# 64 experts: down products of expert e-1 placed between the gate-up pairs of expert e, index buffers four deep

### What does this kernel compute?

```python
buf = jnp.zeros((E * C, H), x.dtype).at[slot].set(x[tok]).reshape(E, C, H)   # E=64, C=192, H=512
g = jnp.einsum('ech,emh->ecm', buf, Wg)                                      # M=352
u = jnp.einsum('ech,emh->ecm', buf, Wu)
out = jnp.einsum('ecm,ehm->ech', jax.nn.silu(g) * u, Wd).reshape(E * C, H)
yk = out[slot].reshape(T, K, H)
y = jnp.sum(yk * topk_w[..., None].astype(yk.dtype), axis=1)
```

### Which lines change?

On PE the block of 18 down products goes; each down product of expert e-1 is issued behind one gate-up pair of tiles 0 and 1 of expert e (nine behind each tile, so the last two of a tile's nine stand together). The third tile (96 wide) is computed by three matmuls of 192 columns per slice that all add up in one PSUM region, so its sum needs no copy on ACT and no addition on DVE; silu and product read it from PSUM. The transposes of the next rows stand between tiles 0 and 1. ACT and DVE do the third tile of e-1 and the scaling of e-1 during expert e, split gate-up weights of e+1 and down weights of e in two separate counts, and the order of their work within an expert is new. The index buffers for gather and add become four deep, and SP's loads wait for the gate-up and down parts separately.

```diff
-        gtok = c_("gtok", [HC, 2, 2], U32)
+        gtok = c_("gtok", [HC, 4, 2], U32)
...
+            def keep_x_lo(e, par, m):
+
+                act.wait_ge(s_cgu, 3 * e + m + 1)
+                if not isinstance(e, int) or e > 0:
+                    act.wait_ge(s_cg, 2 * e + m - 1)
+                nc.scalar.activation(xlC[:, m, :, :], PS[:, cbank(par, m), CAP:2 * CAP], ACT.Copy).then_inc(s_cxlc, 1)
+
+            def silu(e, par, m):
+                if m < 2:
+                    act.wait_ge(s_cg, 2 * e + m + 1)
+                    gate = guC[:, m, 0, :]
+                else:
+                    act.wait_ge(s_cgu, 3 * e + 3)
+                    gate = PS[0:MT[2], cbank(par, 2).start, 0:CAP]
+                if not isinstance(e, int) or e > 0:
+                    act.wait_ge(s_cac, 3 * e + m - 2)
+                nc.scalar.activation(suC[0:MT[m], m, :], gate, ACT.Silu).then_inc(s_csu, 1)
+
+            def hi_act(e, par, m):
+                act.wait_ge(s_cac, 3 * e + m + 1)
+                if not isinstance(e, int) or e > 1:
+                    act.wait_ge(s_cd, 2 * (e - 1))
+                nc.scalar.activation(actC[0:MT[m], par, 0, m, :], acC[0:MT[m], m, :], ACT.Copy).then_inc(s_ahi, 1)
+
+            def scaled(e, par, c):
+                if c == 0:
+                    act.wait_ge(s_wc, 2 * (e + 1))
+                    if not isinstance(e, int) or e > 1:
+                        act.wait_ge(s_add, 32 * (e - 1))
+                        act.wait_ge(s_last[par], (e - par) * 8)
+                act.wait_ge(s_cd, 2 * e + c + 1)
+                nc.scalar.activation(ot[:, par, c, :], PS[0:HC, 4 + c, :], ACT.Copy,
+                                     scale=wcol[:, par, c:c + 1]).then_inc(s_ot, 1)
+
+            def stepC(e, par, back, more):
+                if back:
+                    silu(e - 1, 1 - par, 2)
                 if more:
+                    hi_gu(e + 1, 1 - par, 0)
+                if back:
+                    hi_act(e - 1, 1 - par, 2)
                 if more:
+                    for k in range(1, KH):
+                        hi_gu(e + 1, 1 - par, k)
+                keep_x_lo(e, par, 0)
                 if more:
                     hi_x(e + 1, 1 - par, 0)
                     hi_x(e + 1, 1 - par, 1)
+                silu(e, par, 0)
+                hi_d(e, par, 0)
+                hi_act(e, par, 0)
+                hi_d(e, par, 1)
+                hi_d(e, par, 2)
+                keep_x_lo(e, par, 1)
+                if back:
+                    scaled(e - 1, 1 - par, 0)
+                silu(e, par, 1)
+                if back:
+                    scaled(e - 1, 1 - par, 1)
+                hi_act(e, par, 1)
 
...
+            def stepC(e, four, back, more):
+                par = four % 2
+                if back:
+                    gated(e - 1, 1 - par, 2)
                 if more:
+                    lo_gu(e + 1, 1 - par, 0)
+                if back:
+                    lo_act(e - 1, 1 - par, 2)
                 if more:
+                    for k in range(1, KH):
+                        lo_gu(e + 1, 1 - par, k)
+                gu_sum(e, par, 0)
                 if more:
+                gated(e, par, 0)
+                weights_of(e, par, four, not isinstance(e, int) or e < E - 2)
+                lo_d(e, par, 0)
+                lo_act(e, par, 0)
+                lo_d(e, par, 1)
+                lo_d(e, par, 2)
+                gu_sum(e, par, 1)
+                gated(e, par, 1)
+                lo_act(e, par, 1)
...
-            def stepC(e, par, more):
+            def down_product(e, par, n):
+
+                m, c, t = n // 6, n // 3 % 2, n % 3
+                pa, pb = ((0, 0), (0, 1), (1, 0))[t]
+                r = MT[m]
+                if n == 0:
+                    pe.wait_ge(s_wdl, 3 * (e + 1))
+                    if not isinstance(e, int) or e > 0:
+                        pe.wait_ge(s_ot, 2 * e)
+                    else:
+                        pe.wait_ge(s_res, NTOK)
+                if n % 6 == 0:
+                    pe.wait_ge(s_alo, 3 * e + m + 1)
+                ins = mm(PS[0:HC, 4 + c, :], actC[0:r, par, pa, m, c * HC:(c + 1) * HC],
+                         w_part(par, pb, WGU + m * H, H, r), start=(m == 0 and t == 0), stop=(m == 2 and t == 2))
+                if m == 2 and t == 2:
+                    ins.then_inc(s_cd, 1)
+
+            def gate_up_whole(e, par, m, back):
+
+                b0 = cbank(par, m).start
+                if not isinstance(e, int) or e > 0:
+                    if m == 0:
+                        pe.wait_ge(s_cg, 2 * e)
+                    else:
+                        pe.wait_ge(s_cac, 3 * e)
+                for u in range(2):
+                    for k in range(KH):
+                        if m == 0 and u == 0:
+                            pe.wait_ge(s_wgl, KH * e + k + 1)
+                        lo = k * 2 * M + u * M + m * P
+                        mm(PS[:, b0 + u, 0:2 * CAP], w_part(par, 0, lo, P),
+                           xT[:, par, k, :, :].rearrange("p t n -> p (t n)"), start=(k == 0), stop=False)
+                        last = mm(PS[:, b0 + u, 0:CAP], w_part(par, 1, lo, P), xT[:, par, k, 0, :],
+                                  start=False, stop=(k == KH - 1))
+                        if u == 1 and k == KH - 1:
+                            last.then_inc(s_cgu, 1)
+                        if back:
+                            down_product(e - 1, 1 - par, 9 * m + 4 * u + k)
+                if back:
+                    down_product(e - 1, 1 - par, 9 * m + 8)
+
+            def gate_up_rest(e, par):
+
+                b0 = cbank(par, 2).start
+                pe.wait_ge(s_cg, 2 * e + 1)
+                for u in range(2):
+                    for k in range(KH):
+                        lo = k * 2 * M + u * M + 2 * P
+                        for pa, pb in ((0, 0), (0, 1), (1, 0)):
+                            last = mm(PS[0:MT[2], b0 + u, 0:CAP], w_part(par, pa, lo, MT[2]), xT[:, par, k, pb, :],
+                                      start=(k == 0 and pa == pb), stop=(k == KH - 1 and pa == 1))
+                last.then_inc(s_cgu, 1)
+
+            def stepC(e, par, back, more):
                 pe.wait_ge(s_xlo, 2 * (e + 1))
-                for m in range(3):
-                    r = MT[m]
-                    if not isinstance(e, int) or e > 0 or m > 1:
-                        pe.wait_ge(s_cg, 3 * e + m - 1)
-                    b0 = cbank(par, m).start
-
-                    for u in range(2):
-                        for k in range(KH):
-                            if m == 0 and u == 0:
-                                pe.wait_ge(s_wlo, 7 * e + k + 1)
-                            lo = k * 2 * M + u * M + m * P
-                            mm(PS[0:r, b0 + u, 0:2 * CAP], w_part(par, 0, lo, r),
-                               xT[:, par, k, :, :].rearrange("p t n -> p (t n)"), start=(k == 0), stop=False)
-                            last = mm(PS[0:r, b0 + u, 0:CAP], w_part(par, 1, lo, r), xT[:, par, k, 0, :],
-                                      start=False, stop=(k == KH - 1))
-                    last.then_inc(s_cgu, 1)
+                gate_up_whole(e, par, 0, back)
                 if more:
                     turn_x(e + 1, 1 - par)
-                pe.wait_ge(s_wlo, 7 * (e + 1))
-                if not isinstance(e, int) or e > 0:
-                    pe.wait_ge(s_ot, 2 * e)
-                else:
-                    pe.wait_ge(s_res, NTOK)
-
-                def part(c, ms):
-                    for m in ms:
-                        r = MT[m]
-                        for pa, pb in ((0, 0), (0, 1), (1, 0)):
-                            last = mm(PS[0:HC, 4 + c, :], actC[0:r, par, pa, m, c * HC:(c + 1) * HC],
-                                      w_part(par, pb, WGU + m * H, H, r), start=(m == 0 and pa == pb), stop=(m == 2 and pa == 1))
-                    return last
-                for m in range(2):
-                    pe.wait_ge(s_alo, 3 * e + m + 1)
-                    for c in range(2):
-                        part(c, [m])
-                pe.wait_ge(s_alo, 3 * e + 3)
-                for c in range(2):
-                    part(c, [2]).then_inc(s_cd, 1)
+                gate_up_whole(e, par, 1, back)
+                gate_up_rest(e, par)
             pe.wait_ge(s_acB, 6 * NGRP)
             pe.wait_ge(s_ovTc, 4)
-            stepC(0, 0, True)
-            stepC(1, 1, True)
+            stepC(0, 0, False, True)
+            stepC(1, 1, True, True)
             with pe.Fori(0, E // 2 - 2) as it:
-                stepC(2 * it + 2, 0, True)
-                stepC(2 * it + 3, 1, True)
-            stepC(E - 2, 0, True)
-            stepC(E - 1, 1, False)
+                stepC(2 * it + 2, 0, True, True)
+                stepC(2 * it + 3, 1, True, True)
+            stepC(E - 2, 0, True, True)
+            stepC(E - 1, 1, True, False)
+            for n in range(18):
```

(164 more changed lines are left out.)

31 lines of the change are left out of this document (16 added, 15 removed).

### What does the profiler show before the change?

The page is one execution under the profiler, slowest core; times in us unless marked ns, Lnnn a source line. Parts: engine busy times, 40 slices in busy tenths (PEclk is TensorE's granted clock), DMA queues, the critical chain, the costliest instruction groups (busy, mean ns, idle before and its releaser), DMA issues.

```text
span 1183.6 us, 25353 instructions
## 1 busy us (share of the span) xinstructions
PE 1125.7 (95%) x7109; PEld 988.3 (84%) x7110; DVE 870.8 (74%) x1943; ACT 739.1 (62%) x1507; POOL 499.6 (42%) x457
## 2 busy tenths in 40 slices
PE   4999979999999799999999999999999999999992
PEld 4788866899999788898888889888888988888881
DVE  7687753875333488888888888888888888888861
ACT  3222243223222388888888888888888888888861
POOL 4445310007777444443444434343444435344423
PEclk9999989999999899999999999999999999999996
DMA  4453251114444388888888888888888888888838
GB/s 175 139 196 125 97 194 42 55 54 135 134 145 127 91 266 255 251 269 242 270 255 266 256 251 265 246 270 256 263 258 260 259 249 273 248 271 257 261 50 142
DMA packets 70558, 240.14 MB, mean 203 GB/s; under 512 B 13407, under 2 KB 15583, under 8 KB 61630
## 3 DMA queue, kind: packets, MB, share of 16 engines
q1 hardware_dynamic: 38494, 169.73, 42.8%
q0 software_dynamic: 32032, 70.01, 23.8%
HBM read 193.39 MB, written 48.46 MB: 204 GB/s over the span
## 4 chain that ended last, share of the span: by engine, by line
PE 80%; POOL 9%; issue 4%; DVE 3%; DMA 2%; ACT 1%; POOLq 0%; SPq 0%; DVEq 0%; ACTq 0%
PE PS L1562 25%; PE PS L1579 23%; PE PS L1564 12%; POOL slot_token L534 7%; PE PS L1304 4%; PE PS L1306 4%; PE PS L1305 4%; PE PS L1505 4%; PE PS L1452 2%; PE PS L1410 1%; PE PS L1334 1%; PE PS L1361 1%; DMA rows<-x_rows 1%; PE PS L1402 1%; POOL out L579 1%
## 5 line engine op out<-in xcount | busy, mean ns | idle before, releaser
L1562 PE MATMUL PS<-xT,parts 128*128 128x384 f32 (+1 forms) x1536 | 434.4, 354 | 1.8 <-DVE xT L1215 1.8
L1564 PE MATMUL PS<-xT,parts 128*128 128x192 f32 (+1 forms) x1536 | 387.0, 252 | 0.0
L561 POOL DMA_INDIRECT out<-ot,tokc x128 | 186.2, 1454 | 383.4 <-ACT ot L746 349.7
L1210 DVE TENSOR_TENSOR parts<-raw,parts 128x704 fp32r<-128x704 f32 (+2 forms) x448 | 337.1, 798 | 1.7
L685 ACT ACTIVATE parts<-raw 128x704 fp32r<-128x704 f32 (+2 forms) x448 | 299.8, 711 | 0.0
L1562 PEld LDWEIGHTS PS<-xT,parts 128*128 128x128 f32 (+1 forms) x1536 | 275.6, 179 | 12.9 <-issue 2.0
L1564 PEld LDWEIGHTS PS<-xT,parts 128*128 128x128 f32 (+1 forms) x1536 | 279.5, 182 | 2.8
L1579 PE MATMUL PS<-parts,actC 128*96 128x512 f32 (+1 forms) x1152 | 281.3, 397 | 0.0
L1579 PEld LDWEIGHTS PS<-parts,actC 128*96 128x96 f32 (+1 forms) x1152 | 181.3, 162 | 72.4 <-DVE actC L1252 0.5
L546 POOL DMA_INDIRECT xg<-token_rows,gtok x128 | 136.9, 1070 | 51.6 <-issue 38.4
L534 POOL DMA_INDIRECT slot_token<-tok_id,slot_of x96 | 95.9, 999 | 136.7 <-DVE slot_of L1122 107.7
(11 more groups left out here) (213 smaller groups left out, 1479.6 us busy)
## 6 DMA issues: line engine op xcount, KB each, us to landing
raw<-wgu SPq DMA_DIRECT2D x64, 1408.0 KB
raw<-wdA SPq DMA_DIRECT2D x64, 512.0 KB, 6.5
raw<-wdB SPq DMA_DIRECT2D x64, 192.0 KB, 7.6
xrow<-x_rows SPq DMA_DIRECT2D x8, 1024.0 KB, 6.5
token_rows<-rows SPq DMA_DIRECT2D x4, 1152.0 KB
raw<-ctxT SPq DMA_DIRECT2D x4, 1024.0 KB, 9.9
out<-xrow SPq DMA_DIRECT2D x8, 512.0 KB, 2.9
out<-fb POOLq DMA_DIRECT2D x8, 512.0 KB, 12.6
```

The costliest lines, as they stand in the source:

```text
L561: pool.indirect_dma_start(out, bass.IndirectOffsetOnAxis(ap=tokc[:, par, c:c + 1], axis=0), ot[:, par, c, :], None, bounds_check=T - 1, oo ...
L1210: v.tensor_tensor(w_part(par, 1, lo, n, r), raw[0:r, par * WE + lo:par * WE + lo + n], w_part(par, 0, lo, n, r).bitcast(F32), ALU.subtract ...
L1562: mm(PS[0:r, b0 + u, 0:2 * CAP], w_part(par, 0, lo, r), xT[:, par, k, :, :].rearrange("p t n -> p (t n)"), start=(k == 0), stop=False)
L1564: last = mm(PS[0:r, b0 + u, 0:CAP], w_part(par, 1, lo, r), xT[:, par, k, 0, :], start=False, stop=(k == KH - 1))
```

### How fast was the old version?

| what | value |
|---|---|
| time, median of three runs | 1185.44 us (1185.02 to 1185.91) |
| the profiled execution, its time and its span | 1185.32 us, 1183.6 us |
| PE busy, of the span | 1125.7 us (95%) |
| DVE, ACT, POOL busy | 870.8, 739.1, 499.6 us |
| chain that ended last, PE's share | 80% |
| in it: gate-up 384 columns (L1562), down (L1579), gate-up 192 columns (L1564) | 25%, 23%, 12% |
| mean of one silu on 128 x 192 (L713) | 365 ns |

### What was expected?

PE was taken to bound the 64 experts; savings of 0.34 and 0.05 us less a cost of 0.10 us gave 0.29 us per expert, 18 us over 63 experts: 1167 us, range 1149 to 1187.

### What happened to the run time?

Slower: a run takes 5.0% more time than it did.

| | before | after |
|---|---|---|
| median | 1185.23 us (4 runs) | 1244.89 us (4 runs, 1241.59 to 1248.01) |
| ratio of the times | | 1.0503 (95%: 1.0489 to 1.0518) |
| span of the profiled execution | 1183.6 us | 1239.7 us |
| mean distance between two experts' transposes, 480 to 1090 us | 11.53 us | 12.37 us |

The change made the kernel 59.7 us slower.

What follows compares the result with a forecast made beforehand.

Steps and rivals of the forecast that it cites:

- PE bounds the 64 experts before the change: 64 experts before the change: PE busy all 420 us, DVE 356, ACT 351, so one expert's 11.52 us is PE's own pace.
- PE's own pace, predicted 0.29 us shorter per expert: PE per expert: 0.34 us less from covered weight loads, 0.10 us more for the third tile, 0.05 us less from spread waits.
- the 21 ns: Gate-up pairs on PE: extra time of a 128-wide pair, read as uncovered weight load; covering it saves 0.34 us per expert.
- the sum: Third tile on PE: eight 96-wide pairs took 2.12 us; 24 matmuls instead of 16 were to cost 0.10 us more.
- The 0.05 us hoped for from spreading the block's waits: Down products on PE: 235 ns each against 213 for 512 columns; spreading the block's three waits was to save 0.05 us.
- The deeper index buffers only loosen POOL: Index buffers for gather and add: making them deeper was expected only to loosen POOL; no time was counted for it.
- The strongest way to the slower side: First down product waits for the previous expert's scaling: chain 0.5 us late per expert, 0.2 us net, 1198 us.

### Why was the prediction wrong?

The main cause: the new order on DVE put the gather's indices behind the split of the next expert's turned rows, which waits for the transposes, while the transposes moved to the middle of the step. That closed a loop (transposes of expert e+1, split of the turned rows, indices of e+2, gather of e+2, transposes of e+2) of 12.37 us a turn on average, where PE's own work takes 11.28 us. The 1.09 us over 63 experts are 69 us, and 1244.89 - 1176.58 us, the distance to the kernel in which the indices are made at the start of the step and the gather is issued ahead of the adds, is 68 us. With only the index position put back to the start of the step the kernel took 1189.4 us. The loop bound in about half of the turns: in 25 of 48 PE waited for the rows, and these took 13.01 us. About 9 us of the loss, an estimate, came by way of the clock: in six stretches, 20 us together, it was granted at 1.2 instead of 2.4 GHz shortly after stops of PE of 1.8 to 2.8 us, and a turn with such a stretch took 12.86 us where it else took 11.30.

- That PE bounds the 64 experts before the change, so that the period of 11.52 us is its own pace: right for the kernel before. It stopped being true with the change: PE then waited at the transposes (28.2 us of 400 in the waits) and nowhere else.
- PE's own pace, predicted 0.29 us shorter per expert: right in kind, 0.25 us by measurement (11.28 for 11.53 us, once nothing held PE up). A pair on 128-wide weights with a 512-column product behind it starts about every 0.50 us, which is 286 - 21 + 235 ns as reckoned: the 21 ns are covered. The third tile's 24 matmuls took 2.15 us, where the sum had 2.22. The 0.05 us hoped for from spreading the block's waits did not show. The Trainium skill, TensorE: Matmul & The Clock Gate, section LDWEIGHTS (loading the stationary operand), puts a weight load at its columns over 1.2 ns, an estimate of 107 ns for 128 columns and 80 ns for 96; by that rule 192 columns at full clock, 80 ns, cover the second and leave 27 ns of the first, and the trace agrees in the main: 286 and 265 ns per pair, 21 ns apart.
- "The deeper index buffers only loosen POOL": this is the step that failed. It looked at how many buffers there are and not at when an index is written. Before, the indices came from the start of DVE's step, and 11.7 us lay between the second gather's issue and the transposes that need the rows, which land in about 5.6 us. After, the indices were ready 3 us behind the transposes of the step, and from there to the next transposes everything is in series: 1.2 us to POOL, 2.2 us until the second gather's start, then the landing. Where PE waited, the landing took 6.75 us on average; where it took 4.78 us, the loop was just shorter than PE's own work. No depth of index buffers shortens that.
- The strongest way to the slower side was sought in the right kind of place, a new chain beside PE, but in the wrong chain: the scaling ahead of the first down product. PE never waited for it, neither in the changed kernel nor at the pace of 11.28 us. Only this chain was reckoned, of several that the new order makes.
- The size of the effect hung on parts that were no constants: the gather's first issue took 1.92 us on average where it had been 1.1, and the landing 6.2 us (median) instead of 5.6. A kernel that made the indices 2.25 us later still took 1227 us and not longer than the changed one, since that issue then took 1.00 us and the rows were there 1.6 us sooner after the second one.

What stays open: how much of the landing is due to what runs beside it. The packets that carry an expert's rows took 4.9 us on average where PE waited and 2.6 us where it didn't, beside 338 to 722 KB and 206 to 342 KB of weight loads; in the kernel before they took 2.25 us beside 17 KB. No run moved the loads alone. With one of the two adds left out, a kernel of 1201 us, the rows were there 0.6 us sooner, and the loads beside them were fewer too.

The kernel that runs at 11.28 us throughout is 9 us faster than the one before (10.4 us by the spans of the profiled executions) and not 15, as 63 times the gain in period would make. From its first gate-up matmul to its last down product it is 12.4 us shorter (726.7 for 739.1 us), with 2.9 us in which PE stands still among the first experts; it starts 0.6 us later, and what comes after the last down product takes 1.5 us longer.

### What carries over to other kernels?

When work is put in a new order on several engines, write down for each operand of the bounding engine the whole way back to its own earlier output, through every queue in order; a small instruction that moves behind a dependent one can close a loop, and where its length exceeds the engine's own work it is the period. Take the landing of a DMA in it not as a constant but with the traffic that will run beside it. Deeper buffers loosen only what waits for a free buffer. Make gather indices as early as they can be made, and issue a gather ahead of stores that may wait.

### What did the hardware show?

An indirect DMA's issue on POOL took 0.98 to 1.0 us (gather) or 1.42 us (add) when DVE was idle or read one input from PSUM, and up to about 3.5 us (gather) and 4.0 us (add) when it ran into back-to-back subtractions with both inputs in SBUF. It then ended about as long after the last of them as it takes alone: in the kernel with early indices and the gather ahead of the adds, a gather issued at 807.27 lasted until 810.72, with DVE's three subtractions over at 809.8. The same stretches lie in the changed kernel: the add of 818.27 took 3.58 us (subtractions until 820.5), and the gather of 812.58, inside the down weights' subtractions, 1.93. A single short operation of this kind did not lengthen it: the gather of 814.82 took 0.99 us with a product of 0.36 us beside it. The Trainium skill, SBUF — State Buffer, section SBUF: two separate sides, says that VectorE and GpSimd share a port pair as an exclusive lock, and that a VectorE operation with two SBUF inputs holds it against a GpSimd operation that reads SBUF; for the subtractions these traces agree, and they show that back-to-back ones hold it from the first to the last. Here 0.9 us of the loop's 12.37 were of that kind; with the indices made behind the subtractions the same issue took 1.00 us.
